# Issuing half of every Toeplitz block's bands from ScalarE's queue instead of SyncE's

## Chip, cores and metric

The kernel runs on all eight cores of one Trainium2 chip; each core has 24 of the 192 channels and works alone. The metric is the device time of the slowest core, in microseconds (us). PE is TensorE, DVE is VectorE, ACT is ScalarE, POOL is GpSimd, SP is SyncE.

## What is computed

Two residual depthwise convolutions, each behind a group normalisation over 6 channels (32 groups), on 32 images of 192 x 56 x 56 in float32:

```python
x = x + conv31x31(gn(x), weight, depthwise, pad=15) + bias
x = x + conv11x11(gn(x), kernels built from 4 points, depthwise, pad=5)
```

## The kernel before

**Tiling.** An image is cut into four bands of 16 rows (the last has 8). A channel's tile in SBUF holds band times image, 4 x 32, on its 128 partitions. One convolution of one channel is a *job*: 24 jobs of the 31x31 ("first") and 24 of the 11x11 ("second"). For a job, ACT normalises the channel (`normalise`), DVE transposes it so that columns and images lie in the free dimension, POOL or DVE forms differences of neighbouring columns (`differences`), ACT rounds the operand to its high part (`high_inner`, `high_outer`) and DVE forms the low part (`low_inner`, `low_outer`). PE multiplies by Toeplitz matrices of the taps, three products per matrix: 108 matmuls of 128x192 or 128x224 in a first, 27 of 128x416 or 128x448 in a second. ACT copies the middle result out of PSUM (`copy_middle`), DVE combines and transposes back, POOL adds the residual (`add_residual`), and after a first ACT takes the channel's statistics for the second normalisation (`statistics2`).

**Order.** `JOBS` begins with nine firsts (jobs 0 to 8), then seconds and firsts alternate up to job 35 (14 pairs in all), jobs 36 and 37 are firsts, and jobs 38 to 47 are seconds alone. Every engine runs through the jobs in this order in a loop over n; operands are prepared two jobs ahead (`AHEAD = 2`). In *pass* n ACT does `copy_middle(n)`, `normalise(n+3)`, `high_inner(n+2)`, `high_outer(n+2)`, then `statistics2(n-1)` if job n-1 was a first, and where a group's normalisation falls due, in passes 3, 6, 12, 16, 24, 28 and 39, it also waits for that group's statistics to take their root. In passes 3, 6 and 39 `normalise` comes behind this root.

**Toeplitz blocks.** A job's matrices lie in one *block* of SBUF: the row of taps for each image row, shifted. The rows of the taps lie padded in HBM (`padded1`, `padded2`), and `load_toeplitz` writes a block from there with four DMAs, one per band of rows:

```python
for q in bands:
    (lo, hi), rows = f.windows[q], band_rows(q)
    ...
    slabs = target[2 * (HB * q + first):2 * HB * (q + 1), :].rearrange("p (k n) -> p k n", n=f.slab)
    queue.dma_start(slabs[:, :, lo * f.cell:hi * f.cell].bitcast(F32), src).then_inc(landed, 16)
```

Band 0 writes partitions 0 to 31, band 1 32 to 63, band 2 64 to 95, band 3 112 to 127. For a 31x31 block they carry 558, 828, 702 and 207 KB, 2295 KB together, in rows of 496, 736, 624 and 368 bytes; for an 11x11 block 94.5, 117, 117 and 29.2 KB. A block has one semaphore; PE waits for all four bands before a job. There are two blocks for firsts and two for seconds, so block k+2 may be loaded once job k's matmuls are done (`conv_done`). Once job 36 is done, two more blocks for seconds are laid into block 0 of the firsts, which ACT clears before (L801).

**SP** issues all these loads in the order 0, 2, 1, 3 (`BAND_ORDER`, L492), after each wait for `conv_done`, and besides the loads of x (`x_landed`, six channels' halves of 1344 KB, L507), the stores of the result (L510), the loads of the taps (248 KB, L512) and the padded rows of the 11x11 (L539). ACT issues the parameters' loads and the stores of the padded 31x31 rows (`store_taps1`, L738), and clears block 1 of the firsts (`clear_block1`, L744).

Of the kernel before, what the change touches and what calls it, by code (L numbers as in the profile page):

```python
# [16 lines left out]
C = C_ALL // CORES  # L17
# [44 lines left out]
T_RING = 2  # L62
# [28 lines left out]
def is_first(n):  # L91
    return JOBS[n][0] == FIRST


def ordinal(n):

    return JOBS[n][1] * CG + JOBS[n][2]
# [29 lines left out]


BAND_ORDER = (0, 2, 1, 3)
LATE_BLOCKS = 2  # L130
N_EARLY = EARLY_SECONDS + T_RING


def second_block(k):

    return k % T_RING if k < N_EARLY else (k - N_EARLY + T_RING) % (T_RING + LATE_BLOCKS)

# [5 lines left out]
def next_in_block(k):  # L143
    return next((j for j in range(k + 1, C) if second_block(j) == second_block(k)), None)
# [114 lines left out]
def conv_norm_kernel(nc, x, taps1, bias, coord, radius, weight2, out):  # L259
    f1, f2 = Filter(K1, -1), Filter(K2, 0)  # L260

    with ExitStack() as ctx:
# [3 lines left out]
        def sem(name):  # L266
            return ctx.enter_context(nc.semaphore(name))
# [37 lines left out]
        toep1_landed = [sem(f"toep1_landed{k}") for k in range(T_RING)]  # L305
        toep2_landed = [sem(f"toep2_landed{k}") for k in range(T_RING + LATE_BLOCKS)]
        bufs_zeroed = sem("bufs_zeroed")
# [3 lines left out]
        toep1_zeroed = [sem(f"toep1_zeroed{k}") for k in range(T_RING)]  # L311
        toep2_zeroed = sem("toep2_zeroed")
        idle_cleared = sem("idle_cleared")
# [10 lines left out]
        padded1_begun = sem("padded1_begun")  # L324
        padded1_stored = sem("padded1_stored")
# [17 lines left out]
        conv_done = sem("conv_done")  # L343
# [133 lines left out]
        def raw_half(h, c0=0, c1=CH):  # L477
            return raw[:, h % X_RING, c0 * RUN:c1 * RUN].rearrange("p (c n) -> p c n", n=RUN)

        def dram_half(tensor, h, c0=0, c1=CH):  # L480
            return tensor[:, h * CH + c0:h * CH + c1, :]
# [12 lines left out]
        def load_first(queue, k, bands):  # L494
            load_toeplitz(queue, k, f1, padded1, toep1[:, k % T_RING, :], toep1_landed[k % T_RING], bands)

        def load_second(queue, k, bands):
            b = second_block(k)
            target = toep2[:, b, :] if b < T_RING else toep1[:, 0, (b - T_RING) * f2.block:(b - T_RING + 1) * f2.block]
            load_toeplitz(queue, k, f2, padded2, target, toep2_landed[b], bands)  # L500
# [3 lines left out]
        @block.sync  # L504
        def _(sp):
            def load_x(h):
                sp.dma_start(raw_half(h), dram_half(x, h)).then_inc(x_landed[h], 16)  # L507

            def store(h, c0=0, c1=CH):
                sp.dma_start(dram_half(out, h, c0, c1), raw_half(h, c0, c1)).then_inc(out_stored[h], 16)  # L510

            sp.dma_start(spare[:, AT_WORK1:AT_PADDED2], taps1).then_inc(taps1_landed, 16)  # L512
            for h in range(2):
                load_x(h)

            for k in range(T_RING):
                sp.wait_ge(padded1_begun, 16 * 5)
                sp.wait_ge(toep1_zeroed[k], 1 + k)
                load_first(sp, k, BAND_ORDER)
            sp.wait_ge(padded1_stored, 16 * 4)  # L520

            for n in range(len(JOBS)):
                if n > 0:

                    sp.wait_ge(conv_done, n)
                    k = ordinal(n - 1)
                    if is_first(n - 1):
                        if k + T_RING < C:
                            load_first(sp, k + T_RING, BAND_ORDER)
                        if k + T_RING == C:  # L530
                            for b in range(LATE_BLOCKS):
                                sp.wait_ge(idle_cleared, b + 1)
                                load_second(sp, N_EARLY + b, BAND_ORDER)
                    elif next_in_block(k) is not None:
                        load_second(sp, next_in_block(k), BAND_ORDER)
                if n == 4:
                    sp.wait_ge(w2_lo_ready, 2)
                    for e, size in enumerate((f2.plane, size2)):
                        sp.dma_start(padded2[:, e * f2.plane:e * f2.plane + size], padded2_tile[QUARTER * e:QUARTER * e + C, 0:size]  # L539
                                     ).then_inc(padded2_stored, 16)  # L540
                if n == 5:
                    sp.wait_ge(padded2_stored, 16 * 2)
                    sp.wait_ge(toep2_zeroed, 1)

                    load_second(sp, 0, BAND_ORDER)
                if n == AT[(SECOND, 0, 0)]:
                    load_second(sp, 1, BAND_ORDER)
                for h in LOADED_AT.get(n, []):
                    if h >= X_RING:
                        sp.wait_ge(out_stored[h - X_RING], 16)  # L550
                    load_x(h)
                for h in STORED_AT.get(n, []):
                    if h < X_HALVES - 1:
                        sp.wait_ge(residual_added, AT[(SECOND, h // 2, CH * (h % 2) + CH - 1)] + 1)
                        store(h)

            for h in range(X_HALVES):
                if AT[(SECOND, h // 2, CH * (h % 2) + CH - 1)] + 2 >= len(JOBS):
                    for c in range(CH):
                        sp.wait_ge(residual_added, AT[(SECOND, h // 2, CH * (h % 2) + c)] + 1)  # L560
                        store(h, c, c + 1)
            for h in range(X_HALVES):
                late = AT[(SECOND, h // 2, CH * (h % 2) + CH - 1)] + 2 >= len(JOBS)
                sp.wait_ge(out_stored[h], 16 * (CH if late else 1))
# [74 lines left out]
        def _(act):  # L639
# [38 lines left out]
            def copy_middle(n):  # L678
                conv, g, c = JOBS[n]
                act.wait_ge(middle_done, n + 1)  # L680
                if n >= Y_RING:

                    act.wait_ge(residual_added, n - Y_RING + 1)
                bank = banks(n)[0]
                if conv == FIRST:
                    k = g * CG + c
                    nc.scalar.activation(p2_odd(n), acc[:, bank, 0:JQ * B].rearrange("p (k b) -> p k b", b=B), ACT.Identity,
                                         bias=bias_all[:, k:k + 1])
                    nc.scalar.activation(middles(n), acc[:, banks(n)[1], 0:JH * B], ACT.Copy).then_inc(middle_copied, 1)  # L689
                else:  # L690
                    nc.scalar.activation(p2(n), acc[:, bank, 0:JH * B], ACT.Copy).then_inc(middle_copied, 1)

            def root(f):
                act.wait_ge(var_ready, f + 1)
                nc.scalar.activation(small[:, 5:6], small[:, 4:5], ACT.Sqrt).then_inc(std_ready, 1)
# [45 lines left out]
            def clear_block1(part):  # L741
                size = f1.block // 2
                zeros = bass.AP(xt, AT_EVEN * B, [[N_T * B, P], [0, size]])
                nc.scalar.activation(toep1[:, 1, part * size:(part + 1) * size], zeros, ACT.Copy).then_inc(toep1_zeroed[1], 1)  # L744
# [6 lines left out]
            clear_block1(0)  # L751
            store_taps1(T_RING, C, padded1_stored)
            clear_block1(1)
            root(0)
            for n in range(AHEAD):
                normalise(n)
# [17 lines left out]
            def high_taps2():  # L774
# [2 lines left out]
                act.wait_ge(sums2_ready, 2)  # L777
                nc.scalar.activation(rows2_part(0).bitcast(F32R)[:, :, :, f2.D:f2.L], sums2, ACT.Copy).then_inc(w2_hi_ready, 1)

            for n in range(len(JOBS)):  # L780
                copy_middle(n)
                if n + AHEAD + 1 not in JUST_NORMED:
                    normalise(n + AHEAD + 1)
                high_inner(n + AHEAD)
                high_outer(n + AHEAD)
                if n > 0 and is_first(n - 1):
                    statistics2(n - 1)
                for norm in NORMS_AT[n]:
                    root(NORMS.index(norm))
                if n + AHEAD + 1 in JUST_NORMED:  # L790
                    normalise(n + AHEAD + 1)
                if n == 1:
                    lay_taps2()
                if n == 2:
                    high_taps2()
                if n == LAST_FIRST:

                    act.wait_ge(conv_done, FIRST_JOBS[-2] + 1)
                    for b in range(LATE_BLOCKS):
                        nothing = bass.AP(xt, AT_EVEN * B, [[N_T * B, P], [0, f2.block]])  # L800
                        nc.scalar.activation(toep1[:, 0, b * f2.block:(b + 1) * f2.block], nothing, ACT.Copy).then_inc(idle_cleared, 1)  # L801

        @block.vector
        def _(dve):
# [352 lines left out]
```

## Time and profile before

| | |
|---|---|
| median of 3 runs | 551.23 us (550.16 to 552.3) |
| the profiled execution | 550.95 us |
| its span, slowest core (3) | 549.4 us |
| spans of the eight cores | 542.2 to 549.4 us |
| busy on core 3: PE, DVE, POOL, ACT | 437.8, 422.8, 361.6, 269.0 us |
| PE's waits for Toeplitz loads on core 3 | 65.0 us in 8, the longest 35.6 (the start) |
| queue of SP: share of the 16 DMA engines | 80.5% |
| queue of ACT: share of the 16 DMA engines | 0.7% |

The span runs from the first to the last instruction of a core. Busy time is the union of an engine's instructions; it says nothing of which engine sets the end. A wait is an engine's idle time, put down to what ended it. An issue of a DMA on a queue (SPq, ACTq) lasts until its descriptors are taken, not until the data has landed.

### The profile page before, as it was taken

Reading aid. Unit: us, or ns where it says so; the run is one execution under the profiler, and the core shown is the slowest. Engines: PE = TensorE matmul, PEld = TensorE weight load, DVE = VectorE, ACT = ScalarE, POOL = GpSimd, SP = SyncE. Lnnn points to the kernel's source line nnn. Section 1 sums busy time; section 2 is a strip of 40 time slices with the busy share of each in tenths; the row PEclk is TensorE's granted clock in tenths of the full one; section 3 lists DMA queues with packets and bytes.
Section 4 is the critical chain, followed back from the end, with each engine's and each line's share of the span. In section 5 each row is a group of like instructions: output and inputs, shape, how many; then the busy total and the mean of one; then the engine's idle time right before and its main releaser. Section 6 shows DMA issues by size and latency. Waiting matters only on the chain.

```text
span 549.4 us, 9436 instructions; the slowest of 8 cores (542.2 to 549.4 us)
## 1 busy us (share of the span) xinstructions
PE 437.8 (80%) x3240; PEld 416.9 (76%) x3240; DVE 422.8 (77%) x527; ACT 269.0 (49%) x405; POOL 361.6 (66%) x226
## 2 busy tenths in 40 slices
PE   0049588969579979969979998879969988976873
PEld 0049588969569969959969998769969988965763
DVE  5786857767765968888888899698798756778884
ACT  4444154447455635355446561653655545734430
POOL 7685674366627668297397779289379785536663
PEclk9999888979798979997999999889979997996998
DMA  7797999897997999996993999985995990351522
GB/s 205 210 200 179 232 167 181 153 200 141 202 183 128 187 215 161 163 237 194 167 186 75 240 222 194 175 205 101 148 151 103 244 152 1 72 164 27 154 102 100
DMA packets 127071, 89.56 MB, mean 163 GB/s; under 512 B 69152, under 2 KB 124576, under 8 KB 125008
## 3 DMA queue, kind: packets, MB, share of 16 engines
q1 hardware_dynamic: 126456, 87.67, 80.5%
q10 hardware_dynamic: 568, 1.29, 0.7%
q8 instruction: 26, 0.43, 0.4%
q14 instruction: 21, 0.17, 0.1%
HBM read 76.47 MB, written 12.47 MB: 162 GB/s over the span
## 4 chain that ended last, share of the span: by engine, by line
PE 29%; DVE 17%; issue 14%; POOL 13%; DMA 12%; SPq 8%; ACT 5%; POOLq 1%; DVEq 0%; ACTq 0%
PE acc L1054 29%; DMA toep<-padded 10%; SPq L492 8%; DVE x_lo L894 4%; POOL xt L620 4%; POOL xt L613 3%; DVE xt L875 3%; POOL xt L617 2%; DVE acc L909 2%; POOL raw L627 2%; ACT x_hi L676 2%; DVE x_lo L889 2%; POOL xt L618 2%; DMA padded<-raw 1%; DVE part L865 1%
## 5 line engine op out<-in xcount | busy, mean ns | idle before, releaser
L1054 PE MATMUL acc<-x_hi,toep 128*112 128x224 f32 (+3 forms) x2160 | 428.5, 300 | 104.1 <-DMA toep<-padded 65.0
L1054 PEld LDWEIGHTS acc<-x_hi,toep 128*112 128x112 f32 x2160 | 350.7, 195 | 120.9 <-issue 113.0
L1054 PE MATMUL acc<-x_lo,toep 128*112 128x224 f32 (+3 forms) x1080 | 324.2, 300 | 0.0
L1054 PEld LDWEIGHTS acc<-x_lo,toep 128*112 128x112 f32 x1080 | 210.8, 195 | 3.8
L627 POOL TENSOR_TENSOR raw<-yt,raw 128x896 f32<-128x896 f32 x48 | 132.9, 2769 | 35.6 <-DVE yt L920 35.6
L894 DVE TENSOR_TENSOR x_lo<-xt,x_hi 128x1536 fp32r<-128x1536 f32 (+1 forms) x48 | 102.3, 2131 | 19.0 <-ACT x_hi L676 18.9
L613 POOL TENSOR_TENSOR xt<-xt 128x960 f32<-128x960 f32 x22 | 49.7, 2258 | 101.4 <-DVE xt L875 101.4
L676 ACT ACTIVATE x_hi<-xt 128x1536 fp32r<-128x1536 f32 (+1 forms) x48 | 59.8, 1247 | 78.0 <-POOL xt L618 62.8
L620 POOL TENSOR_TENSOR xt<-xt 128x960 f32<-128x960 f32 x24 | 54.2, 2257 | 37.3 <-DVE xt L875 37.3
L650 ACT ACTIVATE images<-raw,norm 128x896 f32<-128x896 f32 x48 | 55.5, 1157 | 39.0 <-DVE xt L875 26.8
L909 DVE TENSOR_TENSOR acc<-acc,yt 128x896 f32<-128x896 f32 x48 | 52.1, 1085 | 27.6 <-PE acc L1054 25.3
L889 DVE TENSOR_TENSOR x_lo<-xt,x_hi 128x768 fp32r<-128x768 f32 (+1 forms) x48 | 56.3, 1172 | 19.2 <-ACT x_hi L666 19.2
L875 DVE STREAM_TRANSPOSE xt<-images 128x960 f32<-128x960 f32 x48 | 56.2, 1171 | 8.2 <-ACT images L650 5.9
L920 DVE STREAM_TRANSPOSE yt<-acc 128x896 f32<-128x896 f32 x48 | 53.0, 1105 | 3.7
L666 ACT ACTIVATE x_hi<-xt 128x768 fp32r<-128x768 f32 (+1 forms) x48 | 34.4, 717 | 40.2 <-PE acc L1054 20.7
L713 ACT ACTIVATE unread<-raw,part 96x896 bf16<-96x896 f32 (+1 forms) x48 | 41.1, 856 | 2.8
L617 POOL TENSOR_TENSOR xt<-xt 128x512 f32<-128x512 f32 x22 | 35.2, 1601 | 0.0
L618 POOL TENSOR_TENSOR xt<-xt 128x512 f32<-128x512 f32 x22 | 33.3, 1516 | 0.0
L708 ACT ACTIVATE unread<-raw 128x896 bf16<-128x896 f32 x24 | 22.6, 941 | 18.7 <-POOL raw L627 18.7
L901 DVE TENSOR_TENSOR yt<-acc,yt 128x448 f32<-128x448 f32 x24 | 14.8, 618 | 19.8 <-ACT yt L689 11.2
L615 POOL TENSOR_TENSOR xt<-xt 128x512 f32<-128x512 f32 x22 | 28.4, 1292 | 0.0
L865 DVE BATCH_NORM_STATS2 part<-raw 128x6 f32<-128x448 f32 (+1 forms) x48 | 26.5, 605 | 0.0
(70 smaller groups left out, 187.2 us busy)
## 6 DMA issues: line engine op xcount, KB each, us to landing
toep<-padded SPq DMA_DIRECT2D x24, 828.0 KB
toep<-padded SPq DMA_DIRECT2D x24, 702.0 KB
toep<-padded SPq DMA_DIRECT2D x24, 558.0 KB
raw<-x SPq DMA_DIRECT2D x8, 1344.0 KB, 11.8
out<-raw SPq DMA_DIRECT2D x7, 1344.0 KB, 5.7
toep<-padded SPq DMA_DIRECT2D x48, 117.0 KB
toep<-padded SPq DMA_DIRECT2D x24, 207.0 KB
toep<-padded SPq DMA_DIRECT2D x24, 94.5 KB
```

The lines of the kernel that those rows point to most:

```text
L613: nc.gpsimd.tensor_tensor(outer_differences(), shifted_even(), repeated_odd(), ALU.subtract).then_inc(xd_ready, 1)
L617: nc.gpsimd.tensor_tensor(*inner_differences(1), ALU.subtract)
L620: nc.gpsimd.tensor_tensor(outer_differences(), repeated_odd(), shifted_even(), ALU.subtract).then_inc(xd_ready, 1)
L627: nc.gpsimd.tensor_tensor(rows, y_tile(n).rearrange("p (j h e) -> p h j e", h=HB, e=2), rows, ALU.add).then_inc(residual_added, 1)
L650: nc.scalar.activation(image[:, :, 1:1 + W], raw_rows(g, c), ACT.Identity, bias=norm[:, g % 2, 0:1], scale=norm[:, g % 2, 1:2]).then_inc(x ...
L676: nc.scalar.activation(high_part, source, ACT.Copy).then_inc(hi_outer_ready, 1)
L875: nc.vector.transpose(transposed(), image.rearrange("p h (j e) -> p j h e", e=2)[:, :, ::-1, :]).then_inc(xt_ready, 1)
L889: nc.vector.tensor_tensor(low_part, source, high_part.bitcast(F32), ALU.subtract).then_inc(lo_inner_ready, 1)
L894: nc.vector.tensor_tensor(low_part, source, high_part.bitcast(F32), ALU.subtract).then_inc(lo_outer_ready, 1)
L909: common = nc.vector.tensor_tensor(outer(n), outer(n), p2(n).unsqueeze(1).to_broadcast([P, 2, JH * B]), ALU.add)
L920: nc.vector.transpose(y_tile(n).rearrange("p (i s b) -> p s i b", s=2, b=B), outer(n).rearrange("p s (i b) -> p s i b", b=B)).then_inc(ima ...
L1054: last = nc.tensor.matmul(dst, matrix(n, w, part), src[:, cols].rearrange("p (j b) -> p j b", b=B), start=(m == matrices[0][0] and part == ...
```

## The change

Bands 2 and 3 of the loads are issued by ACT on its own queue; SP keeps bands 0 and 1. It holds for every 31x31 block but the second of the start, and for every 11x11 block but the first two. ACT issues them at the head of its pass, with the same wait for `conv_done` as SP has, and ahead of `copy_middle`; for block 0 behind the clearing of block 1.

```diff
 BAND_ORDER = (0, 2, 1, 3)
+LOW_BANDS, HIGH_BANDS = (0, 1), (2, 3)
...
             for k in range(T_RING):
                 sp.wait_ge(padded1_begun, 16 * 5)
                 sp.wait_ge(toep1_zeroed[k], 1 + k)
-                load_first(sp, k, BAND_ORDER)
+                load_first(sp, k, BAND_ORDER if k else LOW_BANDS)
...
-                            load_first(sp, k + T_RING, BAND_ORDER)
+                            load_first(sp, k + T_RING, LOW_BANDS)
...
-                                load_second(sp, N_EARLY + b, BAND_ORDER)
+                                load_second(sp, N_EARLY + b, LOW_BANDS)
...
-                        load_second(sp, next_in_block(k), BAND_ORDER)
+                        load_second(sp, next_in_block(k), LOW_BANDS)
...
             clear_block1(1)
+            act.wait_ge(padded1_begun, 16 * 5)
+            act.wait_ge(toep1_zeroed[0], 1)
+            load_first(act, 0, HIGH_BANDS)
             root(0)
...
+            def reload_high(n):
+
+                k = ordinal(n) + T_RING
+                if not is_first(n):
+                    if next_in_block(ordinal(n)) is not None:
+                        act.wait_ge(conv_done, n + 1)
+                        load_second(act, next_in_block(ordinal(n)), HIGH_BANDS)
+                elif k < C:
+                    act.wait_ge(conv_done, n + 1)
+                    if k == T_RING:
+                        act.wait_ge(padded1_stored, 16 * 4)
+                    load_first(act, k, HIGH_BANDS)
+
             for n in range(len(JOBS)):
+                if n > 0:
+                    reload_high(n - 1)
                 copy_middle(n)
...
+                    for b in range(LATE_BLOCKS):
+                        act.wait_ge(idle_cleared, b + 1)
+                        load_second(act, N_EARLY + b, HIGH_BANDS)
```

## Rows read from the trace of the kernel before

**Rows 1.** Spans and mean granted TensorE clock of two cores

```profile
core 3: 549.4 us, clock 0.926
core 5: 548.0 us, clock 0.802
```

**Rows 2.** Chain that ended last, core 3: start us, us, what

```profile
1.06 3.12 DMA raw<-taps
...
35.63 25.35 PE acc L1054 x216
...
85.03 13.05 PE acc L1054 x108
...
114.19 25.31 PE acc L1054 x216
...
163.32 13.06 PE acc L1054 x108
```

**Rows 3.** Waits of core 5, 36 to 216 us: total, times, longest

```profile
PE acc L1054 <- DMA toep<-padded: 18.8, 5, 4.6
```

**Rows 4.** Timeline of DVE, core 3: start us, us, instruction

```profile
31.59 0.95 DVE L889 TENSOR_TENSOR x_lo<-xt,x_hi 128x768 fp32r<-128x768 f32 x1
```

**Rows 5.** Three windows, core 3: x, band 2, band 3; last columns PEclk, DMA share, GB/s

```profile
48.00:50.00 2.00, 2.00 (x21) 2.00 (x21) 0.23 (x1) 0.24 (x1) 2.00 (x2) 1.00 0.84 342
86.50:89.00 2.50, 2.50 (x16) 2.50 (x15) 2.50 (x1) 0.76 (x4) 0.97 (x1) 0.50 1.20 212
94.00:96.00 2.00, 2.00 (x21) 2.00 (x21) 0.00 (x0) 0.00 (x0) 2.00 (x2) 1.00 0.51 95
```

**Rows 6.** DMA issues of the page: times, KB each (bands 2 and 3, 31x31)

```profile
toep<-padded SPq DMA_DIRECT2D x24, 702.0 KB
...
toep<-padded SPq DMA_DIRECT2D x24, 207.0 KB
```

**Rows 7.** SP's queue, core 3: first and fourth issue of block 5

```profile
98.14 0.58 SPq L492 DMA_DIRECT2D toep<-padded  x1
...
102.40 2.94 SPq L492 DMA_DIRECT2D toep<-padded  x1
```

**Rows 8.** SP's queue, core 3: a fourth issue with nothing queued

```profile
473.98 0.70 SPq L492 DMA_DIRECT2D toep<-padded  x1
```

**Rows 9.** ACT and its queue in the start, core 3

```profile
11.21 3.56 ACT L744 ACTIVATE toep<-xt 128x4032 fp32r<-128x4032 f32 x1 [3.38 <-issue]
11.22 4.38 ACTq L738 DMA_DIRECT2D padded<-raw  x4
15.65 3.56 ACT L744 ACTIVATE toep<-xt 128x4032 fp32r<-128x4032 f32 x1 [0.89 <-issue]
```

**Rows 10.** ACT, core 3, last work of passes 1, 3 and 6

```profile
72.81 0.87 ACT L771 ACTIVATE raw<-raw 32x66 f32<-32x66 f32 x4
...
111.51 1.15 ACT L650 ACTIVATE images<-raw,norm 128x896 f32<-128x896 f32 x1 [2.13 <-DVE norm L848]
...
152.95 1.17 ACT L650 ACTIVATE images<-raw,norm 128x896 f32<-128x896 f32 x1 [2.10 <-DVE norm L848]
```

**Rows 11.** PE, core 3: first matmul of the second job of the 11x11

```profile
196.56 0.69 PE L1054 MATMUL acc<-x_hi,toep 128*112 128x448 f32 x1 [3.60 <-DMA toep<-padded]
```

**Rows 12.** ACT, core 5, last work of pass 6

```profile
154.16 1.16 ACT L650 ACTIVATE images<-raw,norm 128x896 f32<-128x896 f32 x1 [2.11 <-DVE norm L848]
```

**Rows 13.** PE, core 5: first matmul of job 8

```profile
163.87 0.50 PE L1054 MATMUL acc<-x_hi,toep 128*112 128x224 f32 x1 [3.60 <-DMA toep<-padded]
```

**Rows 14.** ACT, core 3, at two heads of passes among the pairs

```profile
281.13 1.50 ACT L676 ACTIVATE x_hi<-xt 128x1536 fp32r<-128x1536 f32 x1 [3.55 <-POOL xt L618]
...
290.58 1.05 ACT L713 ACTIVATE unread<-raw,part 96x896 bf16<-96x896 f32 x1
...
292.53 0.45 ACT L687 ACTIVATE yt<-acc,bias_all 128x224 f32<-128x224 f32 x1
```

**Rows 15.** SP's queue, core 3: first issue after that pair's first job

```profile
273.87 0.58 SPq L492 DMA_DIRECT2D toep<-padded  x1
```

**Rows 16.** Chain that ended last, core 3, among the seconds alone

```profile
513.02 0.82 issue
513.84 0.54 ACT yt L691
```

## The prediction

> **What bounds the kernel now.** I read the spans of all cores first. The time is that of the slowest core, and two cores of different dies are nearly level [rows 1]: core 3 on die 0 (549.4 us) and core 5 on die 1 (548.0 us, lower granted clock). A gain that reaches only one of them is not a gain of the kernel. The profiled execution took 550.95 us, 1.55 us more than core 3's span; I make the sum on spans and add 1.55. The runs' median is 551.23, 0.05% above it.
>
> The chain that ended last shows two stages. Up to about 216 us it alternates between TensorE's matmuls of a job and the landing of a Toeplitz block [rows 2]: matmuls end at 98.08 (85.03 + 13.05), TensorE starts again at 114.19, when the block whose last band was issued at 102.40 [rows 7] has landed and one job lies between. After that no load ends a wait of weight, and the chain runs through the ring transpose, differences, high part, low part. For core 5 the waits say how much the first stage can give: between 36 and 216 us TensorE waited 18.8 us for Toeplitz blocks, in 5 waits [rows 3]. Before that comes the start: TensorE's first matmul at 35.63 waited for block 0 [rows 2], while its moving operand was ready at 32.54 (31.59 + 0.95) [rows 4].
>
> The loads themselves: what limits them? A load of 128 partitions (x) ran at 342 GB/s, band 2 alone at 212, band 3 alone at 95 [rows 5]. Bands 2 and 3 of a 31x31 block are 702 and 207 KB [rows 6], 40% of the block's 2295. A queue also pushes back: in one block, SP's first issue took 0.58 us, its fourth 2.94 [rows 7]; where nothing is queued the fourth takes 0.70 [rows 8].
>
> **SP's side of the change.** SP issues two bands where it issued four. It saves up to 6 us of SP's time per block, but SP is on the path only through the bands it delivers late; those are now ACT's. I cost this at nothing by itself.
>
> **Two queues at once: does a block land sooner?** Band 2 alone runs at 212 GB/s although x reaches 342, and it writes 32 partitions where x writes 128 [rows 5]. If the limit is where the 32 partitions are written, bands 0 and 1 (partitions 0 to 63) and bands 2 and 3 (64 upward) can run side by side. If it is a limit of the 16 engines on short rows, they only take turns. The bounds are no relief, 12.3 us for a whole block (2138 kB at 212 GB/s and 212 kB at 95), and x's rate, 2350 kB at 342 GB/s, 6.9 us. I take relief, near 8 us, since band 3, on half as many partitions as band 2, also has about half its rate. The Trainium skill (SBUF — State Buffer, Door 1: The DMA port swizzle) says that partitions 0 to 63 reach only the eight even ports and 64 to 127 the eight odd ones; by its 27.2 GB/s a port one band would be held to 218 GB/s, which agrees with the 212 measured. The skill also speaks against the change (DMA: Bandwidth & Descriptors, Issuing engines are not separate DMA queues): queues of different engines run on the same 16 DMA engines and only issue time is saved. By that rule the 12.3 us stay; it is the second rival below.
>
> **The start.** Both halves of block 0 can be issued at about 17.6 us: ACT's last long instruction ahead of the new issues, the clearing of block 1, is dispatched at 15.65, and an issue of ACT runs beside an ACTIVATE (four issues, 4.38 us from 11.22, beside 3.56 us from 11.21) [rows 9]. With relief block 0 lands before the operand at 32.54, and TensorE starts at 32.7 instead of 35.63: -2.9 us on every core. Without relief 0.
>
> **When does ACT reach its issues?** This is where I expect most of the gain to go. SP waits for the end of a job and issues at once. ACT comes to the head of pass n only after pass n-1 with its waits for POOL, statistics and, in some passes, a whole normalisation. Bands 2 and 3 then need 718.8 kB at 212 GB/s (3.4) and 212 kB at 95 (2.2), 5.6 us, and a fixed part. For that: taps, 254 kB, took 3.12 us from issue to landing [rows 2], of which 0.7 at x's rate, so 2.4; I take 2.2 and get 7.8 us from ACT's issue to landing. On core 3:
>
> - Block 3 (after job 1): ACT is through with laying the taps of 11x11 at 72.81 + 0.87 = 73.7 [rows 10], where SP issued at 61. It lands at 81.5; before, job 3 started at 85.03 [rows 2]. Jobs 2 and 3 together gain 3.5.
> - Block 5 (after job 3): the pass ends with the normalisation of group 1, whose scaling starts at 111.51 [rows 10]; shifted by the 3.5 that is 108.0, against SP's 98.14 [rows 7]. It lands at 115.8, before at 114.19. The gain is gone, -3.5 turns into +1.6.
> - Block 8 (after job 6): again a normalisation, scaling at 152.95 [rows 10], about 0.5 later for the shift; lands at 161.3, before job 8 started at 163.32 [rows 2]: -2.0.
> - The first stage's last wait, 3.60 us for block 1 of the 11x11 [rows 11], goes, as SP comes to it with less queued: -3.6.
>
> Core 3: -2.0 - 3.6 - 2.9 = -8.5. Core 5 has the same passes, with scaling at 154.16 [rows 12]; there I let the whole 1.6 go through, as its TensorE is slower and ACT sooner waits for a job's end: 155.8 + 7.8 = 163.6 against 163.87 [rows 13], -0.3. It has no wait like that of [rows 11]. So core 5: -0.3 - 2.9 = -3.2. Of its 18.8 us of waits the change removes next to nothing; it moves them from SP's queue to ACT's lag.
>
> **ACT's issue time in the second stage.** Unblocked, two issues cost 0.58 [rows 7] and 0.70 [rows 8], 1.34 with the gap. Head after a first job: the high part of the outer operand starts at 281.13 and takes 1.50: 1.34 fits beside it. Head after a second job: the two squares of statistics run from 290.58 until the copy at 292.53 [rows 14], 1.95 us; fits as well, if ACT's sequencer runs past queued instructions as in [rows 9]. If it does not, this is the price: a copy late by 1.34 delays the scaling and the next high part, which waits there for nothing else. I take 0; the bound is 1.34 in each of 14 pairs, 18.8 us. The wait for the end of the job in front costs nothing: the copy behind it waits for the middle of the following job.
>
> A first job's bands now leave 7 us later there (281.2 against SP's 273.87 [rows 15]) and land at 289.0. Ahead of the job that needs them TensorE has a second, a first and a second: 13.05 [rows 2] and twice half of it (27 matmuls of twice the columns against 108), so not before 273.87 + 26.1 = 300: hidden, 11 us to spare.
>
> **After the last first job.** The four late bands come behind two clears, 4 x 0.64 = 2.6 us at most; I take 0, as it comes once and beside work of all engines. Then, in passes of seconds alone, ACT's copy is on the path: a gap of 0.82 us from 513.02 ends when it starts at 513.84 [rows 16]. Issues of 1.34 from 513.02 end 0.5 later. Six passes have loads, in two of them the issue lies behind longer ACT work: 4 x 0.5 = +2.0 (bounds 0 and 6 x 1.34 = 8.0).
>
> **The sum.** Core 5: 548.0 - 3.2 + 2.0 = 546.8. Core 3: 549.4 - 8.5 + 2.0 = 542.9. The slowest is core 5: 546.8 + 1.55 = 548.4 us, 0.5% under before.
>
> **Rivals.**
>
> - *ACT comes early enough.* If its heads lie as near the job's end as SP's (for instance because the lag shrinks), all waits of [rows 3] go: 548.0 - 18.8 - 2.9 + 2.0 + 1.55 = 529.9. For it: a block at 8 us is well under a job's 13. Against: the normalisations at 111.51 and 152.95. 0.18.
> - *No relief.* Then ACT's pair takes turns with SP's next pair. Block 5: 108.0 + 2.2 + 11.2 = 121.4, 7.2 after 114.19; no gain at the start; 548.0 + 7.2 + 2.0 + 1.55 = 558.8. Half overlapped it is about 553. The skill's queue rule above is this rival. 0.15.
> - *ACT's issues lie open (slower).* At the head after each second job the issues do not run beside the squares, or wait behind an issue of SP that is held back. Price 1.34 x 14 = 18.8: 567.2. It decides from 0.38 us per pair (5.3 us). For it: the chain there goes through ACT's scaling and high part. Against: [rows 9]. 0.22.
>
> **Numbers.** The forecast case, small gain, has 0.45, its own range 544 to 553. The kernel's measurement can tell about 0.5% from no change. Faster by more: 0.22 of my case, 0.18 of the first rival, 0.40. Within: 0.21 + 0.07 = 0.28. Slower: 0.02 + 0.08 + 0.22 = 0.32. The range goes from inside the early rival, 533, to inside the open-issue one, 563.
>
> **What would show it.** Right: TensorE's first matmul near 32.7; ACT's issues for blocks 5 and 8 about 10 us behind SP's for the same block, and TensorE's waits for Toeplitz blocks on core 5 still 15 to 20 us in the first stage; issues of ACT that overlap ACTIVATEs, of 0.6 to 0.7 us; the copies of two neighbouring first jobs as far apart as before. Wrong: waits for loads after 216 us; ACT's issues of 2 us and more; a pair period longer by over 0.4.

## The result: 3.3% slower

| | before | after |
|---|---|---|
| median | 551.24 us (4 runs) | 569.24 us (568.43 to 570.2, 4 runs) |
| ratio, 95% interval | | 1.0327 [1.0301, 1.0354] |
| profiled execution | 550.95 us | 568.87 us |
| slowest core's span | 549.4 (core 3) | 567.3 (core 0) |
| PE's waits for Toeplitz blocks on that core | 65.0 in 8, longest 35.6 | 76.5 in 6, longest 38.6 |
| ACT's queue, share of the 16 DMA engines | 0.7% | 24.3% |

The forecast was 548.4, with 533 to 563 as the range. In the kernel after, `load_toeplitz` issues at L493, the load of x at L508, the matmuls are L1076, ACT's scaling, high parts, middle copies and squares L651, L667/L677, L688 to L692, L714. Spans and clocks, after, against [rows 1]:

```profile
core 0: 567.3 us, clock 0.929
...
core 3: 565.3 us, clock 0.932
...
core 5: 564.6 us, clock 0.940
```

Every core is longer. Core 5 is so although its clock went from 0.802 to 0.940; so its own before and after can't be subtracted for TensorE's time, and below I compare cores of die 0. Its waits for blocks in the first stage nearly doubled, from 18.8 us in 5 [rows 3] to 34.6 us (waits of core 5, 40 to 216 us: total, times, longest):

```profile
PE acc L1076 <- DMA toep<-padded: 34.6, 5, 13.0
```

The chain that ended last, core 0, after (start us, us, what), beside [rows 2]:

```profile
17.23 21.19 DMA toep<-padded
38.56 13.66 PE acc L1076 x108
53.18 22.42 DMA toep<-padded
75.73 13.83 PE acc L1076 x108
...
117.11 8.44 DMA toep<-padded
125.69 12.88 PE acc L1076 x108
...
143.38 20.73 DMA toep<-padded
164.24 13.93 PE acc L1076 x108
```

Three of four loads in it take 21 to 22 us from ACT's issue to landing, where I had reckoned 7.8 for a pair of ACT's; only the third (8.44) comes near. On core 0 TensorE's two worst waits behind the start were those of job 2 and job 7:

```profile
75.73 0.50 PE L1076 MATMUL acc<-x_hi,toep 128*112 128x224 f32 x1 [12.23 <-DMA toep<-padded]
...
164.24 0.50 PE L1076 MATMUL acc<-x_hi,toep 128*112 128x224 f32 x1 [12.85 <-DMA toep<-padded]
```

What was issued for them? The queues of SP and ACT, core 0, after: block 2 (SP's band, ACT's two, SP's x load), then block 5:

```profile
52.29 0.61 SPq L493 DMA_DIRECT2D toep<-padded  x1
...
52.51 0.63 ACTq L493 DMA_DIRECT2D toep<-padded  x1
...
53.18 0.75 ACTq L493 DMA_DIRECT2D toep<-padded  x1
...
53.78 3.10 SPq L508 DMA_DIRECT2D raw<-x  x1
...
100.93 0.57 SPq L493 DMA_DIRECT2D toep<-padded  x1
...
116.41 1.16 ACT L651 ACTIVATE images<-raw,norm 128x896 f32<-128x896 f32 x1 [2.13 <-DVE norm L870]
116.48 0.61 ACTq L493 DMA_DIRECT2D toep<-padded  x1
```

Two different ills are seen. Block 2 was issued by both queues within a microsecond, and its last band landed 22.4 us later, with an x load beside it: something of the transfer. Block 5's bands came 15.5 us after SP's (100.93 to 116.48), behind the scaling of a normalisation: ACT's lag. Where the time went over the whole run is best seen per job. This is the start of the last transposing back of a job on DVE, median of cores 0 to 3, minus that of the kernel before (us), for the changed kernel and nine of the experiments (0 is no difference, + is later; the names are explained below):

| job | 0 | 2 | 5 | 8 | 13 | 28 | 36 | 47 | ratio of medians |
|---|---|---|---|---|---|---|---|---|---|
| after | +3.6 | +10.1 | +12.1 | +12.6 | +15.0 | +15.6 | +16.3 | +16.7 | 1.0327 |
| early | +2.3 | +8.5 | +11.0 | +10.5 | +12.9 | +12.8 | +12.8 | +12.6 | 1.0223 |
| late | -0.5 | -0.3 | +1.7 | +2.8 | +4.2 | +4.6 | +6.5 | +7.1 | 1.0123 |
| tail | 0.0 | +0.1 | +1.8 | +1.4 | -0.4 | 0.0 | +2.3 | +2.7 | 1.0058 |
| lag_one_queue | +2.6 | +2.4 | +8.7 | +9.8 | +7.2 | +7.1 | +7.5 | +6.5 | 1.0164 |
| lagging_back | +2.1 | +6.9 | +3.0 | +4.9 | +6.8 | +6.8 | +7.0 | +6.3 | 1.0153 |
| hold_x | +1.8 | -1.0 | +15.1 | +18.0 | +15.4 | +15.4 | +15.4 | +14.4 | 1.0270 |
| hold_all | +3.0 | -0.8 | +6.7 | +10.4 | +8.8 | +8.7 | +8.8 | +7.9 | 1.0193 |
| prompt | +0.1 | +6.6 | +3.3 | +2.8 | +2.0 | +1.8 | +1.9 | +1.5 | 1.0002 |
| prompt_hold | -0.7 | -2.5 | +0.3 | -1.5 | -3.0 | -3.1 | -3.1 | -3.3 | 0.9927 |

`late` and `tail` issue as before up to job 8 and yet stand there at +1 to +3: so much one profile scatters, and a step of 1 to 3 us in one row of the table shows little by itself. The loss of after is there by job 13 (15.0 of 16.7); in the 34 jobs behind it only 1.7 are added.

### The profile page after: what moved, and what is told of

Read it like the earlier page. It is cut to its first block, busy times and chain, and to the rows that moved or that the text cites. A ratio compares the mean times of both kernels' runs of the same rounds, so it can differ in the third digit from the quotient of the medians.

```text
span 567.3 us, 9483 instructions; the slowest of 8 cores (554.0 to 567.3 us)
## 1 busy us (share of the span) xinstructions
PE 431.8 (76%) x3240; PEld 410.6 (72%) x3240; DVE 424.5 (75%) x527; ACT 268.5 (47%) x405; POOL 361.6 (64%) x226
## 3 DMA queue, kind: packets, MB, share of 16 engines
q10 hardware_dynamic: 50896, 26.00, 24.3%
## 4 chain that ended last, share of the span: by engine, by line
issue 19%; DVE 19%; POOL 18%; PE 13%; DMA 13%; ACT 11%; ACTq 5%; POOLq 1%; DVEq 0%
PE acc L1076 13%; DMA toep<-padded 13%; POOL xt L621 5%; POOL raw L628 5%; POOL xt L614 4%; DVE x_lo L916 4%; DVE xt L897 4%; ACTq L493 3%; POOL xt L618 3%; POOL xt L619 3%; ACT x_hi L677 2%; DVE acc L931 2%; DVE part L887 2%; ACT unread L709 2%; ACT x_hi L667 1%
## 5 line engine op out<-in xcount | busy, mean ns | idle before, releaser
L1076 PE MATMUL acc<-x_hi,toep 128*112 128x224 f32 (+3 forms) x2160 | 423.3, 297 | 127.7 <-DMA toep<-padded 76.5
L1076 PEld LDWEIGHTS acc<-x_hi,toep 128*112 128x112 f32 x2160 | 346.1, 192 | 145.0 <-issue 137.3
L1076 PE MATMUL acc<-x_lo,toep 128*112 128x224 f32 (+3 forms) x1080 | 320.9, 297 | 0.0
L1076 PEld LDWEIGHTS acc<-x_lo,toep 128*112 128x112 f32 x1080 | 208.1, 193 | 3.6
L916 DVE TENSOR_TENSOR x_lo<-xt,x_hi 128x1536 fp32r<-128x1536 f32 (+1 forms) x48 | 102.8, 2142 | 16.1 <-ACT x_hi L677 16.1
L677 ACT ACTIVATE x_hi<-xt 128x1536 fp32r<-128x1536 f32 (+1 forms) x48 | 59.8, 1245 | 74.0 <-POOL xt L619 60.7
L911 DVE TENSOR_TENSOR x_lo<-xt,x_hi 128x768 fp32r<-128x768 f32 (+1 forms) x48 | 58.1, 1211 | 20.7 <-ACT x_hi L667 20.7
L651 ACT ACTIVATE images<-raw,norm 128x896 f32<-128x896 f32 x48 | 55.4, 1153 | 32.0 <-DVE xt L897 22.7
L667 ACT ACTIVATE x_hi<-xt 128x768 fp32r<-128x768 f32 (+1 forms) x48 | 34.3, 714 | 44.9 <-PE acc L1076 20.6
L714 ACT ACTIVATE unread<-raw,part 96x896 bf16<-96x896 f32 (+1 forms) x48 | 41.0, 853 | 2.8
```

The lines of the kernel that those rows point to most:

```text
L651: nc.scalar.activation(image[:, :, 1:1 + W], raw_rows(g, c), ACT.Identity, bias=norm[:, g % 2, 0:1], scale=norm[:, g % 2, 1:2]).then_inc(x ...
L677: nc.scalar.activation(high_part, source, ACT.Copy).then_inc(hi_outer_ready, 1)
L911: nc.vector.tensor_tensor(low_part, source, high_part.bitcast(F32), ALU.subtract).then_inc(lo_inner_ready, 1)
L916: nc.vector.tensor_tensor(low_part, source, high_part.bitcast(F32), ALU.subtract).then_inc(lo_outer_ready, 1)
L1076: last = nc.tensor.matmul(dst, matrix(n, w, part), src[:, cols].rearrange("p (j b) -> p j b", b=B), start=(m == matrices[0][0] and part == ...
```

## The experiments

### What can two queues give? (bench)

Only the loads, in phases, on one or both queues; each phase waits for the one before.

```diff
+PHASES = [((0,), ()), ((0,), (2,)), ((0,), (1,)), ((0, 2, 1, 3), ()), ((0, 1), (2, 3)),
+          ((2, 3), ()), ((2, 3, "x"), ()), (("x",), (2, 3)), ((0, 2), ()), ((0, 1), ()), (("x",), ())]  # (SP, ACT)
```

> Not the convolutions: the kernel only loads Toeplitz bands from zeroed rows, one phase after the other, and then copies x to its output, on all eight cores. Phases: band 0 alone; 0 on SP beside 2 on ACT; 0 beside 1; a whole block on SP in the order 0, 2, 1, 3; the pair 0, 1 on SP beside 2, 3 on ACT; 2, 3 on SP; 2, 3 and then x on SP; x on SP beside 2, 3 on ACT; 0, 2 on SP; 0, 1 on SP; x alone. Relief theory (halves of the partitions can run side by side): 0 beside 2 takes about as long as 0 alone, 0 beside 1 nearly twice, and the split block about 8 us against 12 to 14 on one queue. No-relief theory (what limits is not where it is written): 0 beside 2 and 0 beside 1 take the same, nearly the sum, about 205 GB/s together, and the split block takes as long as on one queue. Row-by-row theory (two queues take turns row by row, whatever the rows' size): with x on the other queue, bands 2 and 3 need 8 rows of x on each engine in addition, about 4 to 5 us more than alone and as long as where x comes behind them in total, while x ends no later.

It leaves the convolutions out. First issue of nine phases on SP's queue, core 0 (0 and 2 on two queues; 0 and 1 on two; a whole block on one; a whole block split as in the change; 2 and 3 alone, on SP; 2, 3 and then x, on SP; x on SP with 2 and 3 on ACT; 0 and 2 on one queue; 0 and 1 on one):

```profile
30.50 0.57 SPq L308 DMA_DIRECT2D toep<-padded  x1
...
38.30 0.57 SPq L308 DMA_DIRECT2D toep<-padded  x1
...
47.57 0.57 SPq L308 DMA_DIRECT2D toep<-padded  x1
...
62.04 0.60 SPq L308 DMA_DIRECT2D toep<-padded  x1
...
75.52 0.57 SPq L308 DMA_DIRECT2D toep<-padded  x1
...
83.34 0.58 SPq L308 DMA_DIRECT2D toep<-padded  x1
...
95.55 0.34 SPq L325 DMA_DIRECT2D raw<-x  x1
...
107.15 0.60 SPq L308 DMA_DIRECT2D toep<-padded  x1
...
115.71 0.57 SPq L308 DMA_DIRECT2D toep<-padded  x1
```

A phase lasts until the next one begins. A block takes 14.5 us on one queue (47.57 to 62.04) and 13.5 split over two: 1.0 us, not the 4 that I had put (12.3 to 8). Bands 0 and 2, which write different halves of the partitions, gain 0.8 (8.6 to 7.8), bands 0 and 1, of the same half, 0.5 (9.7, which ended at 125.45, to 9.3). The difference of the two gains, 0.3 us, is all that this run gives to the writing of two halves of the partitions. The Trainium skill says of the choice of ports (SBUF — State Buffer, "Can I just issue two DMAs to hit both halves?") that it follows a single transfer's span of partitions and "can't fuse two transfers"; the trace agrees, with 0.3 us. The phases with x: bands 2 and 3 alone took 7.8 us (75.52 to 83.34), with x behind them on SP 12.2 in all. With x on SP and the bands on ACT it was 11.6 (95.55 to 107.15). There SP's queue had moved 1.37 of its 1.38 MB within 5.0 us, so the bands ended the phase, 3.8 us later than alone.

### Which half of the run? (early, late, start, tail)

`shared(n)` says after which jobs ACT takes bands 2 and 3; else SP issues all four, as before.

```diff
+def shared(n):
+    return n <= 8      # early; late: n > 8; start: n == -1 (block 0 alone); tail: n > 12
```

> ACT issues bands 2 and 3 only at the start and after jobs 0 to 8, SP all else. If the loss lies in the first stage (jobs that wait for blocks): most of the 18 us stay, 565 to 568. If it lies in ACT's issues among the pairs: 549 to 554.

563.53 us, ratio 1.0223 [1.0181, 1.0265].

> ACT issues bands 2 and 3 only after jobs 9 and later, SP all else. First-stage theory: 551 to 554, the 2 us of the last stage at most. Theory of issues that lie open on ACT in the pairs: 560 or more.

556.62 us, 1.0123 [1.0098, 1.0148].

> Only block 0's bands 2 and 3 on ACT. Relief theory: TensorE starts near 33 us and the time is 548. No-relief theory: SP's block 1 runs beside block 0's bands 2 and 3, TensorE starts at 38 to 39 as in the changed kernel, and the time is 552 to 554.

551.52 us, 1.0017 [0.9999, 1.0036].

> ACT's bands only for the blocks after job 13 and later: the pairs of the second stage and the seconds alone. My step 'hidden in the pairs, +2.0 in the last stage': 551 to 553. Rival 'ACT's issues lie open': 18.8 us in the pairs, 565 to 570. What the traces of the other runs show (nothing between jobs 13 and 47 but about 1.5 at jobs 28 to 31): 550.5 to 553.

554.02 us, 1.0058 [1.0037, 1.0080]. None of the four medians lies in the range that its best theory gave (565 to 568, 551 to 554, 552 to 554, 551 to 553), but each is nearer to it than to the rival's. So of some 18 us, 12.3 (0.0223 x 551) come from the blocks after jobs 0 to 8, 3.6 from those after 9 to 12 (late less tail), 3.2 from all later ones (with its interval, 2.0 to 4.4; together 19.1, as the parts do not add up exactly); the start by itself can't be told from nothing. The rival of 18.8 us in the pairs is refuted: `tail` holds 12 of the 14. The trace of after shows why for most of them (ACT and its queue, core 0, a pair, against [rows 14]):

```profile
297.20 1.49 ACT L677 ACTIVATE x_hi<-xt 128x1536 fp32r<-128x1536 f32 x1 [3.41 <-POOL xt L619]
297.27 0.61 ACTq L493 DMA_DIRECT2D toep<-padded  x1
299.33 0.55 ACT L692 ACTIVATE yt<-acc 128x448 f32<-128x448 f32 x1 [0.64 <-POOL raw L628]
```

The issues run beside the high part, as forecast, and the copy waits for something else. It is not so everywhere. ACT's waits of its copies for its own issues, core 0, after, 216 to 560 us (before has none):

```profile
ACT yt L692 <- issue: 7.7, 8, 1.4
```

Four of these eight come before 440 us, among the pairs, 1.4 us each. In the transposings of after they show as no growth between jobs 13 and 28.

### Taking turns or lag? (hold_x, hold_all, lagging_back, lag_one_queue)

For the first stage's 12.3 us I had two theories. *Taking turns*: whatever SP issues next, an x load or the next block's bands 0 and 1, flies beside ACT's pair and delays it. *Lag*: ACT comes late. Both had been steps of the prediction, the first only in a rival. The four runs below leave block 0's upper bands with ACT, so each also holds what `start` shows (0.9 us, not told from nothing). hold_x and hold_all are `early` with

```diff
+                if n in LOADED_AT and 0 < n <= 9:          # hold_x
+                    held = ordinal(n - 1) + T_RING
+                    sp.wait_ge(toep1_landed[held % T_RING], 16 * BANDS * (held // T_RING + 1))
                 for h in LOADED_AT.get(n, []):
...
                     k = ordinal(n - 1)
+                    if 2 <= n <= 9:                         # hold_all, with the above
+                        held = ordinal(n - 2) + T_RING
+                        sp.wait_ge(toep1_landed[held % T_RING], 16 * BANDS * (held // T_RING + 1))
```

> As the kernel with ACT's bands only in the first stage (blocks after jobs 0 to 8; 563.5 us), and SP holds each x load there (passes 1, 6, 9) until the block it has just issued has landed. Theory 'taking turns' (x rows of 10,752 bytes and ACT's rows of 368 and 624 bytes take turns, so ACT's bands wait for the x load): block 2 lands near 66 us, TensorE starts job 2 at 66 to 68 instead of 75.7, and the end comes 4 to 9 us earlier, 555 to 560. Theory 'lag alone' (ACT comes too late to its issues): job 2 still starts after 74, the time stays at 562 to 565.

565.03 us, 1.0270 [1.0238, 1.0302], above what "taking turns" said (555 to 560). Job by job (TensorE, core 1):

```profile
65.33 0.50 PE L1090 MATMUL acc<-x_hi,toep 128*112 128x224 f32 x1 [3.91 <-DMA toep<-padded]
...
90.29 0.50 PE L1090 MATMUL acc<-x_hi,toep 128*112 128x224 f32 x1 [10.76 <-DMA toep<-padded]
...
131.43 0.50 PE L1090 MATMUL acc<-x_hi,toep 128*112 128x224 f32 x1 [16.09 <-DMA toep<-padded]
```

The mechanism is shown for block 2: with x held, job 2 starts at 65.3 instead of 75.7 (before: 65.60 on core 0, 67.37 on core 3). But the gain is lost at the next blocks (10.8 and 16.1 us of wait). The held x load goes out at 65.26, 0.4 us ahead of SP's next pair (65.69), and ACT's issues for block 5 come 13.4 us behind SP's (104.12 to 117.55), no further behind than in after (15.5). Job 5 starts 13.9 us after them, against 9.2 in after, with more of SP's loads issued from 115.42 on beside them. What the held x load and what SP's next loads add to this, no run separates. What SP's queue moved while ACT's 0.93 MB landed shows the taking turns. After, core 0, 53 to 76 us, SP's queue (q1) and ACT's (q10): packets, MB, share of 16 engines' time:

```profile
q1 hardware_dynamic: 4096, 3.70, 72.3%
q10 hardware_dynamic: 1752, 0.93, 22.1%
```

hold_x, core 1, 50 to 66 us:

```profile
q1 hardware_dynamic: 2344, 1.44, 39.2%
q10 hardware_dynamic: 1752, 0.93, 26.4%
```

The same bytes of ACT's, but in after SP's queue moved 2.3 MB more before they were in: the x load (1.34 MB) and part of block 3. The Trainium skill says that queues of different engines run on the same 16 DMA engines (DMA: Bandwidth & Descriptors, Issuing engines are not separate DMA queues) and that an engine goes in turn through the queues that have work (same page, Queues, rings and completion order). The traces agree: a band of the second queue gets only a share, where on one queue it would have been ahead.

> As the run that holds x, and SP also holds its next pair of bands until the block before has landed, so that no transfer of SP runs beside ACT's pair. Theory 'taking turns': a further 1 to 4 us earlier than with x alone held, 553 to 558. Theory 'lag alone': no earlier than the run before, and since SP's pairs come later, up to 3 us later, 562 to 567.

560.86 us, 1.0193 [1.0166, 1.0220], between the ranges of both theories. It is 4 us better than hold_x, but 10.6 us are left with hardly anything beside ACT's pair. How much of the 10.6 is the hold's own, which makes SP's next pair late, this run does not tell.

> ACT's bands in the first stage only, and there blocks 3, 5 and 8, where ACT comes 10 to 15 us behind SP, have all four bands back on SP. Theory 'lag alone': the loss of the first stage (12.6 us) shrinks to 3 or less, 551 to 554. Theory 'taking turns': block 2, which has no lag but an x load beside it, keeps its 8 us, and the following ones keep most of it: 557 to 562; TensorE starts job 2 at 75 to 76 as in the changed kernel.

```diff
+    return n in (-1, 0, 2, 4, 5, 7, 8)
```

559.00 us, 1.0153 [1.0129, 1.0176]. Job 2, and job 7, whose block (after job 5) also has an x load beside it, still wait, the first as long as in after (TensorE, core 3):

```profile
76.36 0.50 PE L1087 MATMUL acc<-x_hi,toep 128*112 128x224 f32 x1 [12.94 <-DMA toep<-padded]
...
140.17 0.50 PE L1087 MATMUL acc<-x_hi,toep 128*112 128x224 f32 x1 [9.44 <-DMA toep<-padded]
```

> All bands on SP's queue in the first stage, as before, but SP issues bands 2 and 3 only when ACT has come to the head of its pass (ACT raises a semaphore there): the lag of ACT without a second queue. (Block 0's upper bands stay with ACT.) Theory 'lag alone': the whole loss of the first stage is there, 561 to 565. Theory 'taking turns': job 2 starts near 67.5 as before, and only blocks 3, 5 and 8 are late by their lag, 3 to 6 us in all: 554 to 557.

```diff
                         if k + T_RING < C:
+                            if n - 1 <= 8:
+                                load_first(sp, k + T_RING, LOW_BANDS)
+                                sp.wait_ge(act_there, n)   # ACT: wait for conv_done, then raise act_there
+                                load_first(sp, k + T_RING, HIGH_BANDS)
...
```

559.69 us, 1.0164 [1.0134, 1.0194]. Without a second queue job 2 is as before, but job 5's block is late, as its bands 2 and 3 were issued 13.5 us behind band 0 (TensorE, then SP's queue, core 3):

```profile
67.87 0.50 PE L1094 MATMUL acc<-x_hi,toep 128*112 128x224 f32 x1 [5.50 <-DMA toep<-padded]
...
122.00 0.50 PE L1094 MATMUL acc<-x_hi,toep 128*112 128x224 f32 x1 [11.35 <-DMA toep<-padded]
```

```profile
99.42 0.58 SPq L504 DMA_DIRECT2D toep<-padded  x1
...
112.93 0.57 SPq L504 DMA_DIRECT2D toep<-padded  x1
```

So neither theory holds alone: the lag on one queue costs 9.0 us (0.0164 x 551), over the 3 to 6 that "taking turns" allowed it and just under what "lag alone" said, and what is left when the three lagging blocks are on SP costs 8.4. In lag_one_queue SP itself stands while it waits for ACT, so that the padded rows and x behind the bands go out later too; the 9.0 hold this as well. A loss stays when either is removed, and both together are 12.3, less than the sum.

### Both taken away (prompt, prompt_hold, prompt_x_act)

In a pass ACT waits for the end of the same job anyway, for the place of its next high part. Put there, the issues need no further wait. Block 0 is wholly SP's.

```diff
                 high_outer(n + AHEAD)
+                if shared(n):          # 0 <= n <= 8
+                    reload_high(n)
...
-                if n > 0:
-                    reload_high(n - 1)
                 copy_middle(n)
```

> ACT's bands for the blocks after jobs 0 to 8 only, block 0 wholly on SP, and ACT issues them behind its high parts of the same pass (whose first one waits for the end of the same job) instead of at the head of the next pass. Theory 'lag and taking turns, one half of the first stage's loss each': ACT's issues come within 2 us of SP's, the lag's half goes, and about 6 us over before are left from block 2 and the other blocks with an x load beside them: 555 to 559. Theory 'lag alone': 549 to 552. If two queues on time gave relief as I forecast (8 us for a block instead of 12): under 546.

551.37 us, 1.0002 [0.9983, 1.0021]: the whole loss of `early` is gone. What moved is the place of the issues within ACT's program, and block 0, back on SP, which is 0.9 of it by `start`. The forecast "555 to 559" missed. ACT is not quite as prompt as expected: for block 3 it now issues 7.0 us behind SP instead of 11.0 (63.58 to 74.62 in after). Core 0, SP's queue, ACT's queue, and TensorE's start of jobs 2 and 7:

```profile
59.79 0.57 SPq L503 DMA_DIRECT2D toep<-padded  x1
```

```profile
66.78 1.94 ACTq L503 DMA_DIRECT2D toep<-padded  x2
```

```profile
69.32 0.50 PE L1087 MATMUL acc<-x_hi,toep 128*112 128x224 f32 x1 [9.61 <-DMA toep<-padded]
...
148.04 0.50 PE L1087 MATMUL acc<-x_hi,toep 128*112 128x224 f32 x1 [9.18 <-DMA toep<-padded]
```

The two waits beside x loads are still there, 9 us each on core 0 (on cores 1 to 3 11.7 to 13.7 for job 2, 4.5 to 10.0 for job 7). But between them TensorE waits only 1.0 us for blocks on core 0, against 12.9 in after (6.79, 4.78 and 1.31), and the delay of 6.6 us at job 2 is 3.3 at job 5 (the table). It fits with this that the two ills feed each other: a late pair meets SP's next pair or x load, is slowed, and makes the next job end late. No run shows that chain by itself.

> As the run before, and SP holds the x loads of passes 1, 6 and 9 until the block just issued has landed. Both halves of the loss are then taken away. Theory 'lag and taking turns, and almost no relief' (the measured 1 us per block): 545 to 552. Theory 'there is a further cost of two queues': over 554. Relief as I forecast it: under 543.

547.09 us, 0.9927 [0.9906, 0.9949], faster than both kernels. Job 2 now starts before its time in the kernel before (65.60 on core 0), while a wait of 8.4 us is left later. TensorE, core 0, jobs 2 and 8:

```profile
63.40 0.44 PE L1090 MATMUL acc<-x_hi,toep 128*112 128x224 f32 x1 [3.40 <-DMA toep<-padded]
...
162.38 0.50 PE L1090 MATMUL acc<-x_hi,toep 128*112 128x224 f32 x1 [8.36 <-DMA toep<-padded]
```

> As the run named prompt, but the x loads of passes 1, 6 and 9 are issued by ACT right behind its bands 2 and 3, so that they take turns only with the end of SP's band 1, and no wait is added. Theory 'taking turns': 546 to 553, since bands of SP still flying when ACT's x begins are delayed by 1 to 3 us in 3 blocks. If the loss is not from whose queue x is on: 555 and more as in the run prompt.

```diff
+                    for h in LOADED_AT.get(n + 1, []):      # behind ACT's bands, passes 1, 6, 9
+                        if h > 3:
+                            act.wait_ge(padded2_stored, 32)
+                        act.dma_start(raw_half(h), dram_half(x, h)).then_inc(x_landed[h], 16)
```

551.84 us, 1.0019 [1.0003, 1.0034]. By the same medians as in the table, jobs 2 to 8 ran ahead of before by up to 3.8 us except for job 6 (2.4 behind), and job 9 stood 4.9 behind: the x loads of passes 6 and 9 held ACT in the issue for 6.0 and 5.7 us on core 3, with nothing running beside it.

### Whose gain is it? (hold_one_queue, mix)

> All bands on SP's queue as in the kernel before; only the x loads of passes 1, 6 and 9 wait until the block just issued has landed. If the gain of prompt_hold (551.2 to 547.1) comes from the two queues: no gain here, 551 to 554 (the hold adds a gap before each of 3 x loads). If it comes from the hold: 546 to 549.

```diff
+    return n > 99      # no block: all bands on SP, x held as in hold_x
```

551.67 us, 1.0026 [1.0013, 1.0040]: holding x is no gain by itself, it costs 1.4 us. The 0.7% of prompt_hold need the second queue.

> As prompt_hold, but the x load of pass 1 is issued by ACT behind its bands instead of held on SP; those of passes 6 and 9 stay held. In the run prompt_x_act jobs 2 to 8 ran 3 to 4 us ahead of before and lost 8 at the x load of pass 9; if both keep their own sign the time is 544 to 547; if the hold of passes 6 and 9 takes the same from the shifted jobs, 547 to 550.

Here ACT issues the x load of pass 1 behind its bands, and those of passes 6 and 9 are held on SP. 546.84 us, 0.9928 [0.9913, 0.9943], the same as prompt_hold.

## Why the prediction was wrong, step by step

Two steps failed: the relief of two queues, and the 7.8 us from ACT's issue to landing, which carries most of the loss.

- **Two queues at once** failed first. "I take relief, near 8 us" is 11.1 in the chip (13.5 from the issue to the end, less the 2.4 of fixed part), against 12.1 on one queue. That the low rates of bands 2 and 3 in [rows 5] come from a half of the partitions shared by its writers is not borne out: bands 0 and 2 on two queues gain hardly more than bands 0 and 1. What limits them stays open.
- **7.8 us from ACT's issue to landing.** The sum (3.4 + 2.2 + 2.2) supposed ACT's pair to fly alone. Alone on SP's queue it took 7.8 (75.52 to 83.34 in bench), so for that case the sum was right. With an x load and the next bands beside it, it took 22.4 and 20.7. I had set taking turns only into the rival without relief, only against SP's next pair, and had not followed the x loads of passes 1 and 6, which SP issues right behind its bands. The diff moves bands 2 and 3 from ahead of x on the same queue to beside it.
- **The start**, forecast -2.9, also failed: TensorE began at 38.56 (core 0; before 34.71 on that core). SP's next block flies beside ACT's half of block 0. Of this +3.9 little is left later: `start` ends at +0.9 us (0.0017 x 551), not distinguishable from none.
- **ACT's lag** was rightly seen as "where most of the gain goes", and the place of ACT's issues rightly: 74.62 for block 3 against 73.7 forecast, and behind the scaling of the normalisation for block 5. It is the cost that was missed: with 7.8 us behind it a lag of 10 to 15 us seemed to end level with before. The lag on one queue cost 9.0.
- **ACT's issues in the pairs**, taken as 0: near it. Between jobs 13 and 28 0.6 us is added to after's difference. Some copies do wait for an issue, 1.4 us at a time (above), so that "it fits beside" does not hold at every head of a pass. That the median came near the rival's 567.2 is chance: 12.3 of the loss lie in the first stage, where that rival had none.
- **The last stage**, +2.0. The copies come later by what was said, without adding up. ACT and its queue, core 0, after, against [rows 16] (there copies at 513.84 and 520.98):

```profile
516.16 1.00 ACT L677 ACTIVATE x_hi<-xt 128x960 fp32r<-128x960 f32 x1 [0.84 <-POOL xt L621]
516.23 1.34 ACTq L493 DMA_DIRECT2D toep<-padded  x2
517.73 0.54 ACT L692 ACTIVATE yt<-acc 128x448 f32<-128x448 f32 x1 [0.57 <-issue]
...
524.88 0.55 ACT L692 ACTIVATE yt<-acc 128x448 f32<-128x448 f32 x1 [0.57 <-PE acc L1076]
```

  From the high part's start to the copy it is 1.57 us instead of 0.92 (512.92 to 513.84), but from copy to copy 7.15 against 7.14: the 0.65 comes out of the wait ahead of ACT's scaling (2.49 instead of 3.17 us). After job 36 0.4 us are added. `tail` costs 3.2, most of it by job 36. Of that 1.6 comes at one step, from job 28 (0.0) to job 29 (+1.6), and `late` has the same step (4.6 to 6.2); its cause was not followed up.
- **Rivals.** "No relief" had the right mechanism with 0.15 and was priced at 558.8, 10 too low: 7.2 us for one block, no lag cost of its own, no x load. By the rule of the Trainium skill named in the prediction the 12.3 us for a block would have stayed; the chip made 11.1 of 12.1, so the rule was near. The range stopped at 563, 6 us short of the measured time.

Open: why blocks after jobs 9 to 12 cost 3.6; ACT's lag lies there too, but no run separates what makes it up.

## What to carry to other kernels

Before a transfer is moved to a second queue, list what the first queue issues behind it: here the order on one queue had worked as a priority, and on two queues it was lost (job 2 started at 75.7 instead of 65.6). Issue by an engine that computes at the place in its program where it already waits for the event, not at the head of its pass: here the same DMAs of nine blocks at two places of ACT's program were some 11 us apart in the kernel's time. When both were put right, the second queue gave 0.7%: 4.1 us over nine blocks, where the loads by themselves had shown 1.0 per block. Whether it is that gain, or SP's shorter queue, no run separates.

## What the hardware did that I had not expected

An issue on ACT's queue took 0.6 to 0.8 us here, beside an ACTIVATE that ran on. But in some places it took far longer, and ACT stood still behind it. ACT, core 0, after (two issues, 4.72 us together, and the copy behind them; SP had issued an x load at 140.03):

```profile
142.58 1.04 ACT L714 ACTIVATE unread<-raw,part 96x896 bf16<-96x896 f32 x1
142.73 4.72 ACTq L493 DMA_DIRECT2D toep<-padded  x2
...
147.62 0.45 ACT L688 ACTIVATE yt<-acc,bias_all 128x224 f32<-128x224 f32 x1 [3.12 <-issue]
```

And an x load, 1.34 MB in long rows, issued at the same instant on the other queue, made 0.9 MB in short rows end 3.8 us later (11.6 against 7.8).
